# Half tiles with stacked high and low parts on two column tiles, and an accumulating DMA for two subtractions

**Trace summary.** One profiled execution on the slowest core, in us unless ns is written; L12 is line 12 of the kernel. 1 busy time (PEld: TensorE's weight loads), 2 busy tenths in 40 slices (PEclk: granted clock), 3 DMA queues, 4 the chain that ended last, 5 costly groups with the idle time before them and its releaser, 6 DMA issues.

```text
span 46674.7 us, 799822 instructions
## 1 busy us (share of the span) xinstructions
PE 40617.2 (87%) x181584; PEld 17803.4 (38%) x181584; DVE 42320.5 (91%) x63978; ACT 37707.9 (81%) x50851; POOL 20679.5 (44%) x21652
## 2 busy tenths in 40 slices
PE   6979889797997979989797997979979797997976
PEld 2434334343443434434343443434434343443422
DVE  8999999999999999999999999999999999999970
ACT  6878888787887878878787887878878787887863
POOL 3545445454554545445354454545445454453530
PEclk9989999898998989999898998989989898998985
DMA  3000000000000000000000000000000000000015
GB/s 126 1 19 1 7 14 1 19 1 19 1 1 19 1 19 1 3 18 1 19 1 19 1 1 19 1 19 1 1 19 1 19 1 19 2 1 19 1 40 164
DMA packets 468725, 756.32 MB, mean 16 GB/s; under 512 B 143408, under 2 KB 232368, under 8 KB 460208
## 3 DMA queue, kind: packets, MB, share of 16 engines
q1 hardware_dynamic: 373040, 553.28, 3.8%
q10 hardware_dynamic: 69632, 134.23, 0.9%
q0 software_dynamic: 25856, 67.16, 0.5%
HBM read 503.92 MB, written 202.11 MB: 15 GB/s over the span
## 4 chain that ended last, share of the span: by engine, by line
DVE 39%; issue 33%; POOL 13%; DVEq 6%; POOLq 2%; ACT 2%; ACTq 2%; PE 1%; DMA 1%; SPq 1%
POOL D L902 13%; DVE V L730 8%; DVE HK L720 8%; DVE SQ L745 8%; DVE HL L761 3%; DVE PA L757 2%; DVE SQ L751 2%; DVEq L761 2%; DVE V L725 1%; POOLq L906 1%; DVE HK L715 1%; ACTq L622 1%; PE psum L397 1%; ACT V L619 1%; DVE psum L744 1%
## 5 line engine op out<-in xcount | busy, mean ns | idle before, releaser
L397 PE MATMUL psum<-HL,M 128*128 (+2 forms) x179520 | 39671.2, 380 | 5376.7 <-DVE HL L761 4256.7
L397 PEld LDWEIGHTS psum<-HL,M 128*128 128x128 f16 x179520 | 17525.0, 98 | 27522.4 <-issue 7936.2
L902 POOL TENSOR_TENSOR D<-SQ 128x510 f32<-128x510 f32 x5280 | 6717.9, 1272 | 20929.2 <-ACT psum L527 19746.9
L501 ACT ACTIVATE SQ<-psum 128x1530 f32<-128x1530 f32 x5280 | 7642.0, 1447 | 1777.8 <-PE psum L397 1777.8
L914 POOL TENSOR_TENSOR PA<-SQ,PA 128x510 f32<-128x510 f32 x5280 | 6744.0, 1277 | 0.0
L912 POOL TENSOR_TENSOR PA<-PA,SQ 128x510 f32<-128x510 f32 x5280 | 6722.4, 1273 | 0.0
L532 ACT ACTIVATE HL<-V x5808 | 3612.8, 630 | 3479.3 <-POOL V L906 3379.8
L715 DVE TENSOR_TENSOR HK<-PA,psum 128x1020 f32<-128x1020 f32 x5280 | 6388.0, 1210 | 1.1
L522 ACT ACTIVATE D<-D,consts 128x1020 f32<-128x1020 f32 x5280 | 6081.8, 1152 | 0.5
L527 ACT ACTIVATE psum<-D 128x1020 f32<-128x1020 f32 x5280 | 5465.8, 1035 | 4.3 <-DVE HK L715 4.3
L744 DVE SCALAR_TENSOR_TENSOR psum<-SQ,psum 128x510 f32<-128x510 f32 x5280 | 3665.8, 694 | 1908.9 <-POOL D L902 1908.9
(11 more groups left out here) (60 smaller groups left out, 17594.3 us busy)
## 6 DMA issues: line engine op xcount, KB each, us to landing
V<-in_x SPq DMA_DIRECT2D x528, 256.0 KB
SQ<-in_x SPq DMA_DIRECT2D x528, 256.0 KB, 2.7
V<-in_x SPq DMA_DIRECT2D x64, 2048.0 KB, 14.9
out<-V ACTq DMA_DIRECT2D x680, 192.0 KB
HL<-xq_rows SPq DMA_DIRECT2D x688, 128.0 KB, 3.8
HL<-HL SPq DMA_DIRECT2D x2560, 12.0 KB
HL<-HL SPq DMA_DIRECT2D x2560, 2.0 KB
HL<-HL SPq DMA_DIRECT2D x2560, 4.0 KB
```

The lines of the kernel that those rows point to most:

```text
L397: last = nc.tensor.matmul(dst[:, a:z], mats[:, pos, MAT_OF[f, w], :], part(a + d, z + d), start=(i == 0 and j == 0), stop=(i == len(taps) ...
L501: nc.scalar.activation(SQ[:, c, :, IN], psum[:, parity:parity + 3, IN], ACT.Square)\
L902: nc.gpsimd.tensor_tensor(G2[:, c, IN], square_of(Q_, c, parity)[:, IN], square_of(P_, c, parity)[:, IN], ALU.add).then_inc(g2_ready, 1)
```

**Old kernel.**

- median of 3 executions: 46671.22 us (46669.61 to 46686.52)
- profiled execution, its time: 46676.37 us
- its span: 46674.7 us
- TensorE matmul / weight load busy: 87% / 38%
- VectorE (DVE) busy: 91%
- ScalarE (ACT) busy: 81%
- GpSimd (POOL) busy: 44%
- mean granted TensorE clock: 0.942 of full speed

**Task.**

```python
def step(u, _):
    ux, uy, uxx, uxy, uyy = _derivs(u)      # Sobel stencils, twice for the second derivatives; clip to +-10
    g2 = ux * ux + uy * uy
    K = clip((uxx * uyy - uxy * uxy) / ((1 + g2) ** 2 + EPS), -5, 5)
    denH = sqrt(1 + g2 + EPS)
    H = clip(((1 + uy * uy) * uxx - 2 * ux * uy * uxy + (1 + ux * ux) * uyy) / (2 * denH ** 3 + EPS), -5, 5)
    u = u + DT * clip(alpha * K + beta * H, -1, 1)
    return pad(u[:, :, 1:-1, 1:-1], edge), None
u, _ = scan(step, x, None, length=10)
v = posit_round(0.7 * u + 0.3 * x)
y = conv3x3(v, posit_round(W)) + b
```

**Change tried.** A tile becomes two halves of 64 rows, of which 60 are new, at a pitch of 120 rows; the last 32 rows of four planes share one tile, so that a step has 34 tiles (two sides of 17). For the first half the high part stands on partitions 0 to 63 and the low part on partitions 64 to 127 of one operand, and the same for the second half in another operand; one 128 x 64 band matrix, stacked twice, sums both parts in one matmul, and the two halves write to output partitions 0 to 63 and 64 to 127. Three small DMAs a tile bring the parts to these places, for the ten steps and at the start of each group; the halo rows are copied once for each side of 17 tiles. The two subtractions become additions of negated products: VectorE multiplies by -2 and -1, GpSimd sums the weighted products (VectorE did that before), and one accumulating DMA issued by GpSimd adds the sum and the square of R to the two products. The order of the derivatives, and of the work of ScalarE, VectorE and GpSimd within a tile, is changed; the buffers of the denominators go from three to two.

```diff
-PITCH = 124
+HALF = 64
+OWN = 60
+PITCH = 2 * OWN
-TILES = GP * NT + 1
+TILES = GP * NT + 2
-ORDER = (P_, Q_, R_, A_, B_)
+ORDER = (R_, P_, Q_, A_, B_)
...
+            def pack(k, q, made):
+                low_landed(1 - q)
+                sp.sem_clear(low_moved[1 - q])
+                sp.sem_inc(low_free, 1)
+                slot = bass.ds(k, 1)
+                sp.wait_ge(hi_ready, made + k + 1)
+                sp.dma_start(HL[0:HALF, slot, 1, :], HL[HALF:128, slot, 0, :]).then_inc(high_moved, 16)
+                sp.wait_ge(lo_ready, made + k + 1)
+                sp.dma_start(HL[HALF:128, slot, 1, :], LO[HALF:128, q:q + 1, :]).then_inc(low_moved[q], 16)
+                sp.wait_ge(high_moved, 16)
+                sp.sem_clear(high_moved)
+                sp.dma_start(HL[HALF:128, slot, 0, :], LO[0:HALF, q:q + 1, :]).then_inc(low_moved[q], 16)
+
+            def pack_side(side, made, halos):
+                odd = side % 2
+                with sp.Fori(0, SIDE_PL) as pl:
+                    base = pl * NT + side * SIDE
+                    for i in range(NT):
+                        pack(base + i, (i + odd) % 2, made)
+                k = side * SIDE + MID
+                pack(k, odd, made)
+                low_landed(odd)
+                if halos:
+                    copy_side(side)
+                    landed(SIDE_COPIES, halo_done)
+                else:
+                    sp.sem_inc(halo_done, 1)
...
             with sp.Fori(0, GROUPS) as g:
                 with sp.If(fast == 1):
+                    for side in range(2):
+                        pack_side(side, sp.snap(g * (ROUNDS * TILES)), False)
                     with sp.Fori(0, STEPS) as s:
...
+                        made = sp.snap((g * ROUNDS + s + 1) * TILES)
+                        for side in range(2):
+                            pack_side(side, made, True)
...
-            def derivative(f, dst, mats, pos, parts):
+            def derivative(f, dst, pos, slot):
 
                 taps = DERIVS[f][2]
                 for i, (d, w) in enumerate(taps):
-
                     a, z = max(1, -d), min(W - 1, W - d)
-                    for j, part in enumerate(parts):
-                        last = nc.tensor.matmul(dst[:, a:z], mats[:, pos, MAT_OF[f, w], :], part(a + d, z + d),
-                                                start=(i == 0 and j == 0),
-                                                stop=(i == len(taps) - 1 and j == len(parts) - 1))
+                    for b in range(2):
+                        last = nc.tensor.matmul(dst[b * HALF:(b + 1) * HALF, a:z], M16[:, pos, MAT_OF[f, w], :],
+                                                HL[:, slot, b, a + d:z + d],
+                                                start=(i == 0), stop=(i == len(taps) - 1))
                 return last
...
                 def products(T, j):
...
-                    v.scalar_tensor_tensor(pq, pq, 2.0, bank(Q_, parity)[:, IN], ALU.mult, ALU.mult)\
-                     .then_inc(mul_ready, 1)
+                    nc.vector.scalar_tensor_tensor(pq, pq, -2.0, bank(Q_, parity)[:, IN], ALU.mult, ALU.mult)\
+                      .then_inc(mul_ready, 1)
...
-                    v.tensor_tensor(ab, ab, b_, ALU.mult).then_inc(mul_ready, 1)
-                    dve.wait_ge(g2_ready, n(1, Tg))
-                    v.scalar_tensor_tensor(b_, p2, 1.0, b_, ALU.add, ALU.mult).then_inc(mul_ready, 1)
-                    v.scalar_tensor_tensor(q2, q2, 1.0, a_, ALU.add, ALU.mult).then_inc(mul_ready, 1)
-
-                def sum_products(T, j):
-                    c, parity, Tg = j % 3, j % 2, g * TG + T
-                    q2 = square_of(Q_, c, parity)[:, IN]
-                    dve.wait_ge(mul_ready, n(6, Tg, M_QA))
-                    nc.vector.tensor_tensor(q2, q2, bank(B_, parity)[:, IN], ALU.add).then_inc(mul_ready, 1)
+                    nc.vector.scalar_tensor_tensor(ab, ab, -1.0, bank(B_, parity)[:, IN], ALU.mult, ALU.mult)\
+                      .then_inc(mul_ready, 1)
...
-                def period(T, j, slot2, slot3, live=lambda lag: True):
+                def period(T, j, slot2, slot3, third, live=lambda lag: True):
                     if live(0):
                         products(T, j)
                     if live(2):
-                        update(T - 2, j - 2)
+                        update(T - 2, j - 2, third)
                     if live(0):
-                        sum_products(T, j)
+                        triple(T, j)
+                        weighted(T, j)
                     if live(2):
                         clip(T - 2)
-                    if live(0):
-                        triple(T, j)
+                    if live(3):
+                        low_of(T - 3, j - 3, slot3)
                     if live(2):
-                        add_mean(T - 2, slot2)
-                    if live(3):
-                        low_of(T - 3, slot3)
-                    if live(2):
-                        add_gauss(T - 2, slot2)
+                        add_mean(T - 2, j - 2, slot2)
+                        add_gauss(T - 2, j - 2, slot2)
...
-                        low(k, n(1, g * (ROUNDS * TILES) + k))
+                    with dve.Fori(0, SIDE) as turn:
+                        for q in range(2):
+                            k = turn * 2 + q
+                            low(k, q, g * (ROUNDS * TILES) + k)
...
-                def numerators(T, j):
+                def sum_products(T, j):
                     c, parity, Tg = j % 3, j % 2, g * TG + T
...
+                    pool.wait_ge(mul_ready, n(5, Tg, M_QA))
+                    nc.gpsimd.tensor_tensor(products_sum(c, parity)[:, IN], square_of(Q_, c, parity)[:, IN],
+                                            square_of(P_, c, parity)[:, IN], ALU.add).then_inc(sum_ready, 1)
+
+                def accumulate(T, j):
+
+                    c, parity, Tg = j % 3, j % 2, g * TG + T
+                    pool.wait_ge(sum_ready, n(1, Tg))
+                    pool.sem_inc(sums_asked, 1)
+                    pool.dma_start(PA[:, c, :, :], addends(c, parity), accum_op=ALU.add).then_inc(sums_done[c], 16)
 
                 def period(T, j, slot, live=lambda lag: True):
 
                     pool.wait_ge(update_step, n(4, g * TG + T - 3, U_K))
-                    if live(0):
-                        square_sum(T, j)
                     if live(3):
                         if not live(0):
                             pool.sem_inc(edge_go, 1)
+                        pool.sem_inc(edge_go, 1)
                         edges(T - 3, slot)
                     if live(1):
-                        numerators(T - 1, j - 1)
+                        sum_products(T - 1, j - 1)
+                    if live(0):
+                        square_sum(T, j)
+                    if live(1):
+                        accumulate(T - 1, j - 1)
```

More of the change, by code:

```diff
@@ L70, in band_matrices, with packed_matrices @@
             for r in range(128):
[L71 to L74, removed]
-    return m
+                if 0 <= r + off < 128 and r // block == (r + off) // block:
+                    m[r + off, n, r] = v * w / div / unit
+    return m
+def band_matrices(unit):
+    return np.stack([bands(unit, HALF), bands(unit, STRIP)], 1)
+def packed_matrices(unit):
+    one = band_matrices(unit)[:HALF, :, :, :HALF]
+    return np.concatenate([one, one], 0)
 def flow_and_conv(nc, x, alpha, beta, bands16, bands32, wband, bias, xq, out):
@@ L159, in flow_and_conv @@
         g2_ready = sem("g2_ready")
-        det_ready = sem("det_ready")
         pow_ready = sem("pow_ready")
@@ L166, in flow_and_conv @@
         mul_ready = sem("mul_ready")
-        num_ready = sem("num_ready")
+        sum_ready = sem("sum_ready")
+        sums_asked = sem("sums_asked")
+        sums_done = [sem(f"sums_done{i}") for i in range(3)]
+        borders_ready = sem("borders_ready")
+        m32_loaded = sem("m32_loaded")
+        high_moved = sem("high_moved")
+        low_moved = [sem(f"low_moved{i}") for i in range(2)]
+        low_free = sem("low_free")
         update_step = sem("update_step")
@@ L210, in n, with summed @@
             return (tile + PRIME) * per + (k + 1)
+        def summed(c, g, third):
+            return (g * len(range(c, TG, 3)) + third + 1) * 16
         def uses(g, k, q):
-            return g * (TILES // 2 + 1 - q) + (k - q) // 2 + 1
+            return g * SIDE + (k - q) // 2 + 1
         def near(g, k, o):
@@ new lines, in _, with copy_side, copy @@
+            SIDE_COPIES = 14
+            def copy_side(side):
+                first = side * SIDE * 2
+                T = halves[:, first:first + MID * 2, :].rearrange("p (i e) w -> p i e w", i=SIDE_PL)
+                S = halves[:, first + MID * 2:first + SIDE * 2, :]
+                end = 2 * NT
+                def copy(dst, src):
+                    sp.dma_start(dst, src).then_inc(halo_copied, 16)
+                for part in (0, HALF):
```

(170 more changed lines are left out.)

240 lines of the change are left out of this document (132 added, 108 removed).

**Outcome.** Slower: a run takes 9.3% more time than it did.

The changed kernel takes 51,002.66 us (median of 4, 50,992.23 to 51,024.32) against 46,673.02: 1.0929 times the time before, 95% interval 1.0916 to 1.0942. It is 9.3% slower, outside the range, and the forecast was 1.3% faster.

The account below looks back on a forecast made before the run. VectorE was taken as the limit before, ScalarE's 6.77 us a tile as the floor after. Sum: 46,671 - 2,740 (steps) + 2,030 (packing at group starts) + 100 (other stages) = 46,060 us, range 45,200 to 48,500.

Parts of the forecast that it names:

- the halo copies: Copies of halo rows in the steps: the prediction gives them no term and no size.
- the packing at the start of a group: Before VectorE's steps, 34 tiles packed by two serial transfers, about 4.4 us each; about 127 us x 16 = 2,030 us lost.
- the added tile: In the ten steps, 34 tiles a step for 33, so 5,440 tiles in place of 5,280.
- The usual tile: In the ten steps, 6.95 us a tile for 7.68; with the added tile a gain of 2,740 us.
- the sum that left VectorE: In each tile of the steps, one 0.68 us sum leaves VectorE, which is left with about 6.65 us.
- the reordered waits: Two multiplications waiting for GpSimd move behind the update, so VectorE's 0.37 us wait a tile goes.
- ScalarE's 6.77: ScalarE's unchanged 6.77 us a tile becomes the floor in the steps.
- an accumulating transfer that lands late: Rival in the steps: GpSimd's transfer misses the update; tile 7.4 us, kernel about 48,500 us; slower overall 0.40.
- halves that share TensorE's time: Rival in the steps: two column tiles not side by side; tile 7.4 us, kernel about 48,500 us; slower overall 0.40.
- a lower clock: Rival in the steps: TensorE's granted clock falls under lighter load; tile 7.4 us, kernel about 48,500 us; slower overall 0.40.
- the other stages: Outside the ten steps, stages grow by one tile in 33, some 100 us lost.

**Why the prediction was wrong: one queue for packs and halo copies.**

**The main cause.** The change puts all rearranging of the operands into one queue, SyncE's: the packing, which brings the high and low parts of a tile into place with three small DMAs, and the copies of the halo rows. It lets VectorE's low part run ahead of the packing by one tile only. Whatever holds this queue holds VectorE. Two things hold it: 14 halo copies in a row after every 17 tiles, and the packing of all 34 tiles before the first step of each group. With both left out the changed kernel took 46,128.6 us, 1.2% less than the 46,684 of the kernel before, measured beside it; with them 51,003. The halo copies alone are 3,088 us of that (47,915 us without them) and the packing 1,839 (49,164 us without it).

**The step that failed: the halo copies had no term in the sum.** The prediction counted the packing at the start of a group and the added tile as losses, and put the halo copies at nothing, without a reason. Before, SyncE issued 48 of them a step, about 0.6 us each, and VectorE's low part never waited for SyncE; the change makes it wait. SyncE has time for both on average, since a pack takes 4.3 us and a tile 7.14. But the copies come at once: 16.75 us of issue and the landing behind it, 18.5 us in all, more than two tiles, while VectorE's low part may be only one tile ahead. In the trace the low part stands for 6.01 us there, and the update before it for 3.42 us on an accumulating transfer. Issued two to a tile between the packs of the next side, the same 14 copies left the kernel at 48,494 us: 2,509 of the 3,088 us came back with all copies made. VectorE's wait for SyncE fell by 2,210 us there, and that for the accumulating transfer by 255; what was left, 579 us, is nearly all wait for that transfer, 549 us more than without copies.

**The packing at the start** was forecast at 127 us a group, 2,030 us; leaving it out gave 1,839. Two transfers in series at 2.0 us each set it, as forecast. The Trainium skill, DMA: Bandwidth & Descriptors, section "Anatomy of one DMA — SWDGE (gpsimd) path", gives a fixed cost of about 2.0 us, whatever the size, to a DMA that GpSimd issues. The packing is issued by SyncE, and there the trace shows the same, 64 KB in 2.0 us from issue to landing.

**The usual tile** was forecast at 6.95 us and is 7.14, which gives 5,280 x 7.68 - 5,440 x 7.14 = 1,700 us and not 2,740. The direction was right: the sum that left VectorE and the reordered waits did shorten it from 7.68, and GpSimd's sum of squares now holds VectorE for 149 us in the whole kernel instead of 1,909. What is missing lies partly in TensorE. Its halves do run side by side. Pairs of weight loads, one pair for each tap and its two matmuls, stand 0.43 us apart in one stretch of the changed kernel and 0.2 us apart in another (start, duration, idle before):

```profile
10207.52 0.18 PEld L498 LDWEIGHTS psum<-HL,M 128*64 128x64 f16 x2 [0.24 <-issue]
...
10207.95 0.18 PEld L498 LDWEIGHTS psum<-HL,M 128*64 128x64 f16 x2 [0.24 <-issue]
...
10214.32 2.73 PEld L498 LDWEIGHTS psum<-HL,M 128*64 128x64 f16 x28 [2.24 <-DVE SQ L870]
```

The granted clock of the two stretches (third figure from the end) was 0.50 and 1.00:

```profile
10207.00:10210.00 3.00, 2.91 (x14) 1.26 (x16) 2.96 (x6) 2.72 (x5) 0.00 (x0) 0.50 1.04 202
10214.00:10218.00 4.00, 3.64 (x32) 1.76 (x34) 3.96 (x7) 4.00 (x8) 0.70 (x2) 1.00 0.86 164
```

510 columns in 0.43 us is 1.2 GHz, the lower of the two levels of the clock, with both halves in that time; one behind the other they would need 0.85 us there. Before, TensorE was busy for 488 of 500 us at a granted clock of 1.00; now it waits for VectorE inside every tile, and the clock changes between the levels, 0.82 on average in such a stretch. At the lower one 17 taps take 17 x 0.43 = 7.2 us, as long as a tile. With 10 taps for 17 the usual tile fell to 7.03 us, so TensorE accounts for about 0.1 us. More load won only a part of the clock back: with one derivative formed twice it rose from 0.83 to 0.89 in the steps, and the kernel took 746 us more. What keeps the tile at 7.03 us and not at ScalarE's 6.77 was not isolated.

**A loss that nobody named.** TensorE's loop over the steps now holds 34 tiles of code in a row. It goes round nine times in a group, and each time one tile takes 10.8 us, 3.7 more than usual, or 3.7 x 144 = 530 us in the kernel. Code loading rose from 4 packets to 1,790 (29.33 MB). TensorE stops for 2.85 us (median) at the turn of this loop, and in 141 of 144 turns a packet of code starts there; at the other ends of tiles in the steps it goes on at once. With 10 taps for 17 the packets fell to 142, none at the turns, and the stop and the long tile were gone; with one derivative formed twice they rose to 2,182, the stop to 4.2 us and the long tile to about 12.5. So the stop goes with the code that is loaded and not with the turn by itself; a shorter body with the same matmuls was not tried. The Trainium skill, Runtime: NRT & Kernel Launch, section "Instruction fetch mechanics", says that a taken branch to code outside the pages at hand makes the engine wait for a fetch; the traces agree in that the stop at the turn came and went with the packets there.

**The rivals in the prediction.** It named as the way to a slower kernel an accumulating transfer that lands late, halves that share TensorE's time, or a lower clock, at 48,500 us. The transfer landed in 5.0 us (median), at the upper end of the 4 to 5 estimated, and late beside the halo copies, 8.4 us; the halves do not share; the clock did fall, and TensorE's time at the lower clock accounts for about 0.1 us of a tile. None of them is the main cause.

**The sum.** -1,700 (usual tile) + 3,088 (halo copies) + 1,839 (packing at the start) + 530 (end of a step) = 3,760 of the 4,330 us measured. Some 420 more lie between the groups: with copies and packing both left out, the last update of a group to the first of the next still takes 313.6 us where it took 287.2 before, 26 us a group. The prediction had put the other stages at 100 us; the 16 more tiles of the mixing are a part of it, and the rest of these 420 and the last 150 us were not told apart. Of the 4,943 us between forecast and measurement the halo copies are thus 3,088, the usual tile 1,040, the end of a step 530 and the time between groups 320, less the 190 by which the packing was put too high; 150 stay open.

**What to carry to other kernels.**

Count for every queue that feeds the limiting engine not only its work per tile but its longest burst, and set that against how far the engine may run ahead: here 4.3 us of packing in a tile of 7.1 us was harmless and 18.5 us of halo copies with one tile of slack cost 3.1 ms. Transfers that nobody needs at once go between the others, here two to a tile; a queue of their own was not tried. A rearrangement by DMA that is hidden in the steady state is paid in full wherever the pipeline starts anew, and a loop body unrolled from 2 to 34 tiles had a price where it turns, 3.7 us a time here.

**What the runs showed of the hardware that was not expected.**

- The issue of 14 small copies in a row took SyncE 16.75 us, 1.2 us each; spread in pairs they took 1.43 us a pair, and single DMAs on the same queue about 0.5 us.
- An accumulating transfer of 512 KB within SBUF landed in 5.0 us (median), and in the stretch of the halo copies the update waited 3.42 us for one; those in flight beside such a burst landed in 8.4 us (median). Waits for it summed to 1,079 us in the changed kernel and to 274 without the copies.
- TensorE, busy for 319 of 500 us of the steps, was granted a clock of 0.82; busy for 488 in the kernel before, 1.00. With 10 taps for 17 it was busy for 270 and granted 0.66.
- At the turn of a loop of 34 tiles of code TensorE stopped for 2.85 us (median of 144), and not at all where the body had 10 taps for 17.
